# Final node stages of a two-layer graph kernel run in batches of four row tiles, and one engine's attention turns written out

### What is the reference?

```python
# x: 4096 x 256, adj: 4096 x 4096 (float32); LN is layernorm without gamma and beta
h = maximum(LN(x), 0)
S = adj + eye;  Rf = S / rowsum(S);  Rb = S / colsum(S)[:, None]
Xf = Xb = Xa = h;  Z = 0
for s in range(2):
    A  = attention(Xa)                # softmax over the smallest set with mass 0.9
    Xf = Rf @ Xf;  Xb = Rb @ Xb;  Xa = A @ Xa
    Z += Xf @ U1[s] + Xb @ U2[s] + Xa @ U3[s]
x = x + LN(h + Z) * gamma + beta      # first layer, residual
h = maximum(LN(x), 0)
A = (adj != 0)
x = x + A @ (h @ W + b) / sum(A, axis=0)[:, None]
```

### What does the change do?

VectorE's turns of both attention stages are written out, all 16 as straight code with constants, where the loop was; the other engines keep their loops. The six blocks of the end become one, `finish`, that goes through batches of four row tiles: TensorE turns a tile's eight 128-column pieces (Xf, Xb and both attention results) and accumulates their eight products in one PSUM tile, VectorE adds Z to four tiles at once and takes the moments, ScalarE applies the first norm, VectorE makes the residual and its moments, ScalarE applies the second norm with the relu, and TensorE turns and multiplies the hidden rows of batch m-1 between the tiles of batch m. The copies out of PSUM are shared by VectorE (first half) and ScalarE (second half). Beta is added to x by GpSimd, as before. Declarations of small tiles and semaphores are left out below.

```diff
--- before.py
+++ after.py
@@ -1025,7 +1025,8 @@
             for q in range(G):
                 dve_copy(dve, 0, 0, q)
             dve_begin(dve, 0, 0)
-            turns(dve, dve_turn)
+            for k in range(NG):
+                dve_turn(dve, k, k % 2, k == 0, k == NG - 1)
             dve.drain()
             dve_settle(dve, NG - 1, 1)
             for q in range(G):
@@ -1480,50 +1481,290 @@
                 dve_add(dve, NH - 1, s)
...
-def residual(nc, mem, x):
...
+def finish(nc, mem, a):
+    K = 8
+    Q = BT // 2
...
+        fb = [sb(f"fb{p}", [P, BT, 2 * D]) for p in range(2)]
+        ab = [sb(f"ab{p}", [P, 2, BT, D]) for p in range(2)]
+        xin = [sb(f"xin{p}", [P, BT, D]) for p in range(2)]
+        scaled = [sb(f"scaled{p}", [P, BT, 2 * D]) for p in range(2)]
+        xT = [sb(f"xT{i}", [P, K, P]) for i in range(2)]
+        y = sb("y", [P, BT, D])
+        h = [sb(f"h{p}", [P, BT, D]) for p in range(2)]
+        hT = [sb(f"hT{i}", [P, 2, KC, P]) for i in range(2)]
+        hid = [sb(f"hid{i}", [P, 2, D]) for i in range(2)]
...
+        ps_t = [pb(f"ps_t{i}", [P, K, P]) for i in range(2)]
+        ps_z = pb("ps_z", [P, BT, D])
+        ps_h = pb("ps_h", [P, 2, KC, P])
+        ps_hid = pb("ps_hid", [P, 2, D])
...
+            def load(m):
+                sp.dma_start(fb[m % 2][:], rows(mem.fb_d, m)).then_inc(batch_in[m % 2], 16)
+                sp.dma_start(ab[m % 2][:, 0], rows(mem.rows_d, m)).then_inc(batch_in[m % 2], 16)
+                sp.dma_start(ab[m % 2][:, 1], rows(mem.rows1_d, m)).then_inc(batch_in[m % 2], 16)
+                sp.dma_start(xin[m % 2][:], rows(a["x"], m)).then_inc(batch_in[m % 2], 16)
+
+            load(0)
+            for n in range(6):
+                sp.dma_start(mem.U[:, n], a["u"][n].rearrange("(k p) n -> p k n", p=P)).then_inc(weights_in, 16)
+            sp.dma_start(mem.W[:], a["w"].rearrange("(k p) n -> p k n", p=P)).then_inc(weights_in, 16)
+            for row, vector in enumerate(("gamma", "beta", "b")):
+                sp.dma_start(mem.rows[:, row], a[vector].partition_broadcast(P)).then_inc(rows_in, 16)
+            sp.dma_start(mem.Z[:], mem.z_d.rearrange("(t p) d -> p t d", p=P)).then_inc(z_in, 16)
+            load(1)
+            for m in range(2, NB):
+
+                sp.wait_ge(z_done, m - 1)
+                load(m)
...
+        def pe_turn(pe, m, q):
+            t = BT * m + q
+            pe.wait_ge(batch_in[m % 2], 64 * (m // 2 + 1))
+            pe.wait_ge(scaled_ready, t + 1)
+            if t >= 2:
+                pe.wait_ge(low_copied, t - 1)
+                pe.wait_ge(high_copied, t - 1)
+            for k in range(K):
+                tile = scaled[m % 2][:, q, k * P:(k + 1) * P] if k < 4 else \
+                    ab[m % 2][:, (k - 4) // KC, q, k % KC * P:(k % KC + 1) * P]
+                last = nc.tensor.transpose(ps_t[t % 2][:, k], tile, mem.ident[:])
+            last.then_inc(transposed, 1)
+        def pe_multiply(pe, m, q):
+            t = BT * m + q
+            pe.wait_ge(low_copied, t + 1)
+            pe.wait_ge(high_copied, t + 1)
+            if q == 0 and m > 0:
+                pe.wait_ge(product_read, m)
+            for k in range(K):
+                w = mem.U[:, 1 + 2 * (k // KC), k % KC] if k < 4 else mem.U[:, 4 + (k - 4) // KC, k % KC]
+                last = mm(nc, ps_z[:, q], xT[t % 2][:, k], w, k == 0, k == K - 1)
+            last.then_inc(product_ready, 1)
+        def pe_turn_hidden(pe, m, i):
+            pe.wait_ge(h_ready, BT * m + 2 * i + 2)
+            if Q * m + i > 0:
+                pe.wait_ge(hT_ready, Q * m + i)
+            for q in range(2):
+                for k in range(KC):
+                    last = nc.tensor.transpose(ps_h[:, q, k], h[m % 2][:, 2 * i + q, k * P:(k + 1) * P], mem.ident[:])
+            last.then_inc(h_turned, 1)
+        def pe_multiply_hidden(pe, m, i):
+            pe.wait_ge(hT_ready, Q * m + i + 1)
+            if Q * m + i > 0:
+                pe.wait_ge(hid_read, Q * m + i)
+            for q in range(2):
+                for k in range(KC):
+                    last = mm(nc, ps_hid[:, q], hT[i][:, q, k], mem.W[:, k], k == 0, k == KC - 1)
+            last.then_inc(hid_ready, 1)
+        @block.tensor
+        def _(pe):
+            pe_turn(pe, 0, 0)
+            pe.wait_ge(weights_in, 7 * 16)
+            for m in range(NB + 1):
+                if m < NB:
+                    for q in range(BT - 1):
+                        pe_turn(pe, m, q + 1)
+                        pe_multiply(pe, m, q)
+                if m > 0:
+                    pe_turn_hidden(pe, m - 1, 0)
+                if m < NB:
+                    pe_multiply(pe, m, BT - 1)
+                if m > 0:
+                    pe_multiply_hidden(pe, m - 1, 0)
+                    pe_turn_hidden(pe, m - 1, 1)
+                if m + 1 < NB:
+                    pe_turn(pe, m + 1, 0)
+                if m > 0:
+                    pe_multiply_hidden(pe, m - 1, 1)
+        def act_scale(act, m, q):
+            t = BT * m + q
+            act.wait_ge(batch_in[m % 2], 64 * (m // 2 + 1))
+            if m >= 2:
+                act.wait_ge(transposed, BT * (m - 2) + q + 1)
+            act.activation(scaled[m % 2][:, q, 0:D], fb[m % 2][:, q, 0:D], ACT.Copy, scale=mem.rrow[:, t:t + 1])
+            act.activation(scaled[m % 2][:, q, D:2 * D], fb[m % 2][:, q, D:2 * D], ACT.Copy,
+                           scale=mem.rcol[:, t:t + 1]).then_inc(scaled_ready, 1)
+        def act_copy(act, m, q):
+            t = BT * m + q
+            act.wait_ge(transposed, t + 1)
+            if t >= 2:
+                act.wait_ge(product_ready, t - 1)
+            act.activation(xT[t % 2][:, 4:8], ps_t[t % 2][:, 4:8], ACT.Copy).then_inc(high_copied, 1)
+        def act_root(act, m, i):
+            act.wait_ge(var_ready[i], m + 1)
+            act.activation(std[i][:], var[i][:], ACT.Sqrt).then_inc(std_ready[i], 1)
+        def act_normalize(act, m):
+            act.wait_ge(scale_ready[0], m + 1)
+            if m > 0:
+                act.wait_ge(z_done, m)
+            for q in range(BT):
+                last = act.activation(y[:, q], mem.Z[:, BT * m + q], ACT.Identity, bias=shift[0][:, q:q + 1],
+                                      scale=rstd[0][:, q:q + 1])
+            last.then_inc(y_ready, 1)
+        def act_hidden(act, m):
+            act.wait_ge(scale_ready[1], m + 1)
+            if m >= 2:
+                act.wait_ge(h_turned, Q * (m - 1))
+            for q in range(BT):
+                act.activation(h[m % 2][:, q], mem.Z[:, BT * m + q], ACT.Relu, bias=shift[1][:, q:q + 1],
+                               scale=rstd[1][:, q:q + 1]).then_inc(h_ready, 1)
+        def act_copy_hidden(act, m, i):
+            act.wait_ge(h_turned, Q * m + i + 1)
+            if m > 0:
+                act.wait_ge(hid_ready, Q * (m - 1) + i + 1)
+            act.activation(hT[i][:], ps_h[:], ACT.Copy).then_inc(hT_ready, 1)
+        @block.scalar
+        def _(act):
+            for q in range(BT):
+                act_scale(act, 0, q)
+            for m in range(NB + 1):
+                for q in range(BT):
+                    if m < NB:
+                        act_copy(act, m, q)
+                    if m + 1 < NB:
+                        act_scale(act, m + 1, q)
+                    if q == 1 and m > 0:
+                        act_root(act, m - 1, 1)
+                        act_hidden(act, m - 1)
+                if m > 0:
+                    act_copy_hidden(act, m - 1, 0)
+                    act_copy_hidden(act, m - 1, 1)
+                if m < NB:
+                    act_root(act, m, 0)
+                    act_normalize(act, m)
+        def dve_copy(dve, m, q):
+            t = BT * m + q
+            dve.wait_ge(transposed, t + 1)
+            if t >= 2:
+                dve.wait_ge(product_ready, t - 1)
+            dve.tensor_copy(xT[t % 2][:, 0:4], ps_t[t % 2][:, 0:4]).then_inc(low_copied, 1)
+        def dve_moments(dve, m, i):
+            dve.drain()
+            for q in range(BT):
+                dve.bn_stats(stats[i][:, q], mem.Z[:, BT * m + q])
+            dve.drain()
+            for q in range(BT):
+                dve.bn_aggr(moments[i][:, q], stats[i][:, q])
+            dve.drain()
+            dve.tensor_scalar(var[i][:], moments[i][:, :, 1], EPS, None, ALU.add).then_inc(var_ready[i], 1)
+            dve.wait_ge(std_ready[i], m + 1)
+            dve.reciprocal(rstd[i][:], std[i][:])
+            dve.drain()
+            dve.scalar_tensor_tensor(shift[i][:], moments[i][:, :, 0], -1.0, rstd[i][:],
+                                     ALU.mult, ALU.mult).then_inc(scale_ready[i], 1)
+        def dve_sum(dve, m):
+            tiles = slice(BT * m, BT * (m + 1))
+            if m == 0:
+                dve.wait_ge(z_in, 16)
+            dve.wait_ge(product_ready, BT * (m + 1))
+            dve.tensor_tensor(mem.Z[:, tiles], ps_z[:], mem.Z[:, tiles], ALU.add).then_inc(product_read, 1)
```

(91 more changed lines are left out.)

### What did one profiled run look like?

One profiled execution on the slowest core, in us unless ns is written; L12 is line 12 of the kernel. 1 busy time (PEld: TensorE's weight loads), 2 busy tenths in 40 slices (PEclk: granted clock), 3 DMA queues, 4 the chain that ended last, 5 costly groups with the idle time before them and its releaser, 6 DMA issues. The chain is left out here.

```text
span 4156.1 us, 59271 instructions
## 1 busy us (share of the span) xinstructions
PE 3110.7 (75%) x17028; PEld 2196.7 (53%) x17028; DVE 2960.3 (71%) x7586; ACT 1847.2 (44%) x1771; POOL 299.1 (7%) x167
## 2 busy tenths in 40 slices
PE   0999852877778778757399948849999988692899
PEld 0888730656556556514255535525555555571678
DVE  2444537988888888278888888988888885158544
ACT  2344526767677676234254434515545552212100
POOL 0777200000000000000000000000000000002000
PEclk9999986889889888879699979979999998896999
DMA  4999550000000000125144424425445444331387
GB/s 134 371 387 388 192 168 1 5 5 4 4 6 4 4 4 6 44 80 153 53 146 146 148 91 129 138 73 150 147 145 153 135 138 126 110 98 59 130 279 279
DMA packets 357091, 501.96 MB, mean 121 GB/s; under 512 B 28848, under 2 KB 229872, under 8 KB 356848
## 3 DMA queue, kind: packets, MB, share of 16 engines
q1 hardware_dynamic: 347632, 487.06, 35.4%
q10 hardware_dynamic: 9216, 12.59, 0.8%
HBM read 390.48 MB, written 109.05 MB: 120 GB/s over the span
## 5 line engine op out<-in xcount | busy, mean ns | idle before, releaser
L55 PE MATMUL a_ps_o<-VF,a_WT 128*128 128x256 f32 x4096 | 926.2, 380 | 0.0
L55 PEld LDWEIGHTS a_ps_o<-VF,a_WT 128*128 128x128 f32 x4096 | 777.7, 191 | 121.0
L55 PE MATMUL a_ps_s<-a_ring 128*128 128x512 f16 x3072 | 734.4, 380 | 37.8 <-DMA a_ring<-fbs_d 30.7
L521 ACT ACTIVATE a_WT<-a_ps_t 128x512 f32<-128x512 f32 x512 | 295.0, 596 | 1045.5 <-PE a_ps_t L412 1043.0
L55 PE MATMUL a_ps_l<-KH,QS 128*128 128x512 f16 x512 | 246.3, 481 | 576.9 <-DVE a_E L576 565.4
L55 PEld LDWEIGHTS a_ps_s<-a_ring 128*128 128x128 f16 x3072 | 290.8, 98 | 362.5 <-DMA a_ring<-fbs_d 62.3
L634 DVE SCALAR_TENSOR_TENSOR a_work<-a_E,a_point 128x4096 f32<-128x4096 f32 x96 | 430.1, 4480 | 43.2 <-issue 38.9
L55 PEld LDWEIGHTS a_ps_l<-KH,QS 128*128 (+1 forms) x512 | 57.8, 113 | 720.9 <-DVE a_E L576 641.4
L55 PE MATMUL sx_ps<-V,sx_hl 128*128 (+2 forms) x3072 | 345.1, 275 | 107.7 <-POOL sx_hl L1171 100.6
L412 PE MATMUL a_ps_t<-ident,a_factor 128*128 128x128 f32 x2048 | 319.0, 294 | 84.6 <-ACT a_WT L521 59.9
L55 PEld LDWEIGHTS sx_ps<-V,sx_hl 128*128 128x128 f16 x3072 | 299.4, 98 | 153.4 <-issue 101.6
(11 more groups left out here) (247 smaller groups left out, 3635.9 us busy)
## 6 DMA issues: line engine op xcount, KB each, us to landing
a_ring<-fbs_d SPq DMA_DIRECT2D x544, 256.0 KB, 3.2
sx_raw<-adj_t_in SPq DMA_DIRECT2D x128, 512.0 KB, 5.8
hl_d<-sx_hl SPq DMA_DIRECT2D x128, 512.0 KB, 5.1
a_ring<-hl_d SPq DMA_DIRECT2D x512, 128.0 KB, 3.0
sh_raw<-adj_t_in SPq DMA_DIRECT2D x128, 512.0 KB, 4.8
VF<-rows_d SPq DMA_DIRECT2D x16, 512.0 KB, 7.9
fb_d<-a_second ACTq DMA_DIRECT2D x32, 256.0 KB, 2.0
mfb_rows<-fb_d SPq DMA_DIRECT2D x32, 256.0 KB, 2.7
```

Of the source, the lines that this page charges most:

```text
L55: return nc.tensor.matmul(out, lhsT, rhs, start=start, stop=stop, skip_group_check=True)
L521: act.activation(WT[:, m % HC], ps_t[:, m % TS], ACT.Copy).then_inc(wT_copied, 1)
```

### What were the times without the change?

| | us |
|---|---|
| time, median of 3 | 4154.52 |
| the profiled execution's own time | 4157.86 |
| its span in the trace | 4156.1 |
| weight loads of the stages in question issued at | 3580.31 |
| last VectorE instruction of `mh` begins at | 3904.43 |
| granted TensorE clock, mean | 0.896 of full speed |

### Faster or slower?

New time over old: 0.9962, so close to no change.

| | before | after |
|---|---|---|
| time, median, us | 4157.34 (6 runs) | 4140.62 (6 runs) |
| the profiled execution's span, us | 4156.1 | 4142.2 |
| first attention with both projections, first to last block of QS | 581.4 to 1772.2: 1190.8 | 580.9 to 1749.9: 1169.0 |
| second attention, to the first load of the end stage | to 3580.31: 1808.1 | to 3554.67: 1804.8 |
| end stage, to the first adjacency load of the last stream | to 3905.60: 325.3 | to 3893.27: 338.6 |

The ratio is 0.9962, with a 95% interval of 0.9949 to 0.9975: 16.7 us faster, where 4070 us, 85 us faster, was predicted. The attention stages gained 25 us together. The end stage, forecast 58 us shorter, is 13 us longer.

What follows compares the result with a forecast made beforehand. VectorE was taken to bound both attentions, and TensorE's work plus its idle time the end stage. Gains of 27 us and 58 us sum to 85 us, giving 4070 us, between 4038 and 4105 in 8 of 10 cases.

Steps and rivals of the forecast that it cites:

- 27 from VectorE's written-out attention turns: Both attention stages: straight code removes VectorE's one gap per loop iteration, about 27 us gained in sum.
- 58 from the joined end stage: End stage: batches replacing the six blocks gain net 84.6 + 20 - 22 - 24, about 58 us.
- The step that failed: Joined end stage: TensorE waits for VectorE's sum, moments and hidden rows before the next copy, 3 us per batch, 24 us.
- The stage's other terms: End stage: 84.6 us idle time and 20 us overheads removed, 22 us for the last batch given back, TensorE's work unchanged.
- TensorE's own work stays: End stage: TensorE's work is unchanged; one attention result is 34.8 us of products and 12.6 us of turns.
- The 84.6 us of idle time under the norms: Six end blocks: TensorE idles 84.6 us during norms and residual; batches put that work under TensorE's.
- Barriers, fills and the VectorE-paced rows: End stage: barriers, pipeline fills and the second layer's VectorE-paced rows are removed, an estimated 20 us gained.
- The last batch: End stage: its sum, norms, residual and hidden rows have nothing to hide under, about 22 us given back.
- VectorE's gaps would go: Both attentions: six gaps each before the loop's first mass instruction, 17.0 and 21.9 us, vanish in straight code.
- 17 us for the first: First attention: nothing behind the gap waits long for another engine, so 17 us is counted as gain.
- 10 for the second: Second attention: VectorE's later 42.6 us wait for ScalarE's factor grows after gaps go; half counted as gain, 10 us.
- The strongest way to the other side: Both written-out places: engines wait for instructions at many places, 4 us in each of 30 VectorE turns, about 4240 us; slower: 0.04.

### Why was the prediction wrong, and where it was right?

**The main cause.** The forecast was 85 us: 27 from VectorE's written-out attention turns and 58 from the joined end stage. The change as a whole gave 16.7 us, because the written-out turns gave some 27 us (with them alone the kernel took 4128.85 us) and the joined stage took about 12 of them back (4140.62 us with both). The joined stage was meant to run the norms under TensorE's products; it does, but in each batch TensorE then stands idle for about 11 us for another reason. The rows of batch m+1 can be asked for only when the residual of batch m-1 has released their buffer, and need about 10 us to land; ScalarE scales them early in batch m, ahead of the square root for batch m-1's second norm; its queue runs in order, so the root waits for the load, VectorE's reciprocal for the root (61.8 us in sum), VectorE's next copy for that, and TensorE's products for the copy (77.5 us). With a third set of buffers alone, so that the loads come a batch earlier, the kernel took 4074.34 us; with ScalarE's scaling moved behind the root alone, and the loads as late as before, 4068.37 us. TensorE's wait for the copy fell to 19.2 us in the first and 20.4 us in the second, VectorE's wait for the root to 4.3 us in both.

**The step that failed** was "in each batch TensorE waits for VectorE ... an estimated 3 us per batch, 24 us". As built, a batch took 39.1 us. In the two kernels without the wait behind the load it took 27.5 us, so that wait costs 11.6 us in each of the batches that have one; over six of them that is 70 us, about the 69.5 us by which the third buffer shortened the stage (338.6 to 269.1). The estimate had priced VectorE's own work (sum, moments, hidden rows, copy) and took ScalarE and the loads as never late. For that part it was nearer: without the wait behind the load, TensorE waits for VectorE for 1.35, 1.80 and 1.85 us in one batch, 5 us instead of 3.

**The clock was no term of the sum**, and it added to the loss. The granted clock in and after one such wait, from the windows of the kernel as changed (start:end, length, busy us of each engine, clock, DMA share and rate):

```profile
3729.00:3733.00 4.00, 3.74 (x18) 3.28 (x19) 3.83 (x7) 0.00 (x0) 0.00 (x0) 1.00 0.04 12
3733.00:3745.00 12.00, 0.96 (x9) 0.72 (x7) 1.89 (x10) 3.00 (x8) 2.77 (x4) 0.65 0.60 214
3745.00:3751.00 6.00, 6.00 (x16) 4.84 (x17) 0.44 (x1) 2.63 (x6) 0.00 (x0) 0.55 0.01 3
3751.00:3756.00 5.00, 5.00 (x31) 4.46 (x30) 0.69 (x1) 1.39 (x3) 0.00 (x0) 1.00 0.00 0
```

TensorE worked at 1.00 (2.4 GHz), was busy for 0.96 of 12 us, and then ran at 0.55, mostly the lower level of 1.2 GHz, through the next 6 us. The same 16 matmuls take 6.39 us there and 3.72 us after a wait of 1.80 us in the same batch. This is one of the slower cases: behind the six waits (8.4 us once, 10.9 to 11.1 us five times) the 16 matmuls took 5.2 to 6.5 us, 5.8 us on average, so the clock is about 2.1 us of the 11.6 per batch and TensorE's longer idling the rest. The whole stage says the same: with ScalarE's scaling moved behind the root it took 263.46 us and TensorE was busy for 192.42 us of them,

```profile
3553.76:3817.22 263.46, 192.42 (x960) 163.87 (x960) 114.32 (x280) 89.67 (x193) 22.25 (x32) 0.91 0.30 105
```

where it was busy for 204.26 of 338.60 us in the kernel as changed. Of the 75.1 us between them, 11.8 are the same matmuls at a lower mean clock (0.82 against 0.91) and 63.3 are idle time. The Trainium skill, "TensorE: Matmul & The Clock Gate", section "HAM oscillation — how this bites in real kernels", tells of a kernel whose wait for DMA in each tile drops the clock each time; the trace agrees, though TensorE's wait here is for a copy and the DMA stands three links behind it. That the clock has this share is a comparison between and inside the traces; no run held the clock up and kept the wait.

**The stage's other terms** missed on both sides, and their sum came out right partly by luck. The forecast for the stage was 325 - 58 = 267 us; with the wait behind the load taken away it measured 263.4 us (new order) and 269.1 us (third buffer). That TensorE's own work stays held there: 192.2 us busy before, 192.4 us with the new order. The 84.6 us of idle time under the norms went, as forecast. Barriers, fills and the VectorE-paced rows, put at 20 us, returned about 36 us. These are TensorE's waits in the six blocks of the kernel before:

```profile
PE mfb_ps_t L1407 <- ACT mfb_scaled L1389: 31.6, 1, 31.6
PE mh_ps_z L55 <- DVE mh_xT L1434: 12.3, 29, 0.6
PE ma_ps_t L1407 <- DMA ma_rows<-rows_d: 3.1, 2, 2.7
PE mb_ps_t L1407 <- DMA mb_rows<-rows_d: 3.0, 2, 2.8
```

Of the first, 14.2 us are left as the fill of the new stage; the other three waits went. Given back were not 22 + 24 = 46 us but about 57: that is what TensorE still idles behind the fill with the new order (71.0 us of the 263.46, less 14.2). Put together, 84.6 + 36 - 57 is 64 us, where the stage with the new order was 62 us shorter than the six blocks. The last batch, put at 22 us, took 27.9 us in the kernel as changed, from its sum at 3865.40 to the next stage's first load at 3893.27. Not priced at all was the first batch: the second batch's loads queue behind the weights and Z, and TensorE waits 12.2 us for a copy that ScalarE makes only after scaling those rows.

**The attention** was right in that VectorE's gaps would go, and in the sum: 17 us for the first and 10 for the second, 27 us, against 27.6 us with the written-out turns alone. The gaps of 17.0 and 21.9 us that VectorE had when its loop returned are gone. That the sum fits so well is luck: the split was off in both halves. The first attention gave 21.8 us (23.7 us with the turns alone), since short waits for issue went too: 3.0 us at L796 and 2.6 us at L715 fell to 0.4 us or less. All waits for issue that the trace lists there fell from 35.8 to 6.3 us, more than the stage gained; what took the difference is not shown. The second gave 3.3 us and not 10: its waits for issue fell from 54.1 to 22.7 us, the 21.9 us of gaps among them, and 23.8 us came back as waiting for ScalarE's factor (82.7 to 106.5 us). That half of the gaps would stay a gain was a guess; the trace before already had VectorE waiting for that factor fourteen times, and by the program ScalarE may start on it when VectorE closes a turn, before the gap, so that VectorE arrives earlier and waits longer. No run made ScalarE's factor earlier, so that this is why the gain stayed at 3.3 us is read from the traces and not tested.

**The strongest way to the other side**, gaps for instructions everywhere in straight code, did not come: VectorE's wait for issue before its mass instruction fell from 38.9 us to 0.2 us over the whole kernel. The Trainium skill, "Runtime: NRT & Kernel Launch", section "Instruction fetch mechanics", says that fetching runs ahead along straight code and that a taken branch out of the fetched window must wait for its target. The trace agrees: 2.8 us (first attention) and 3.65 us (second) per return of the loop, and none of it at that place in the written-out turns. Straight code was not quite free of waits for issue, though: VectorE has one of 1.1 us and one of 3.2 us at L693, and TensorE one of 5.2 us in the second batch of the joined stage.

### What carries over to other kernels?

When stages are joined into a software pipeline, write each engine's queue down in order and ask of every entry what it may have to wait for; an early entry of the next batch that hangs on a load holds up all that stands behind it, even a root of 0.2 us on which two other engines hang. Ask also what releases the buffer of the next load: here the longest-held of three tensors, x, held back the loads of all, and one more buffer or one moved call was worth some 70 us. Before counting a removed gap, look whether the engine later waits for work that was started before the gap; if so, the gap comes back there.

### What did the runs show of the hardware that was not expected?

- A gap on TensorE of about 11 us with 1 us of work in it cost more than itself: the next 16 matmuls took 5.2 to 6.5 us (6.39 us where the granted clock was read, 0.55), against 3.72 us at 1.00. Behind waits of 1.35 to 1.85 us they took 3.72 us.
- Not every skipped branch stalls. VectorE's conditional repair of unfinished rows is skipped in 29 of 32 turns with a gap of at most 0.3 us behind it, in the loop and in the straight code of the kernel after alike (with the turns alone one is 1.2 us); where the repair is entered and its inner part skipped, 3 times, the next instruction (L896) starts about 3.6 us late in both (10.6 and 10.9 us in sum). In the first case a 4.48 us instruction runs on VectorE meanwhile, which may be what hides it; that was not tried.
- SyncE took 12.54 us over one issue, the second batch's first load behind 8832 KB already asked for in the stage, where the same issue takes 0.37 us later in the stage.
